# Where a graph and mixture-of-experts kernel keeps its result sums: a scratch tensor or the output itself

### What is the reference?

```python
def ffn(x, Wr, W1s, b1s, W2s, b2s, W1p, b1p, W2p, b2p):
    gelu = lambda t: jax.nn.gelu(t, approximate=False)
    shared = gelu(x @ W1s + b1s) @ W2s + b2s            # F = 1024
    rw = jax.nn.softmax(x @ Wr, axis=-1)
    topw, topi = jax.lax.top_k(rw, 2)
    topw = topw / jnp.sum(topw, axis=-1, keepdims=True)
    mask = jnp.sum(jax.nn.one_hot(topi, 8) * topw[..., None], axis=-2)
    h = gelu(jnp.einsum('bsd,edf->bsef', x, W1p) + b1p)
    priv = jnp.einsum('bsef,efd->bsed', h, W2p) + b2p
    return shared + jnp.einsum('bsed,bse->bsd', priv, mask)

x = x + gnn(layernorm(x), edges)
x = x + ffn(layernorm(x)[None], ...)[0]
```

### What does the change do?

The stores of the shared sums go to `out`, the last of them only as far as row N - 1 (the last step is half a step, with 106 rows). The routed scatters add to `out`, with a bound on the index: rows with a token number above N - 1 are skipped. The tensor `result_sums` and the copy at the end are gone.

```diff
-    acc_dram = nc.dram_tensor("result_sums", (NP + UT, D), f32).ap()
...
                 def sums_out(v):
                     sp.wait_ge(sh.s_yd, v + 2)
                     n = len(tiles(v))
-                    sp.dma_start(acc_dram[v * UT:v * UT + n * P, :].rearrange("(h p) d -> p h d", p=P), x1[:, v % XRING, 0:n, :]).then_inc(s_acc[v % XRING], 16)
+                    if n == 2:
+                        sp.dma_start(out[v * UT:v * UT + n * P, :].rearrange("(h p) d -> p h d", p=P), x1[:, v % XRING, 0:n, :]).then_inc(s_acc[v % XRING], 16)
+                    else:
+                        sp.dma_start(out[v * UT:N, :], x1[0:N - v * UT, v % XRING, 0, :]).then_inc(s_acc[v % XRING], 16)
...
                         for h in range(2):
-                            pool.indirect_dma_start(out=acc_dram, out_offset=bass.IndirectOffsetOnAxis(ap=meta[:, h, 0:1].bitcast(u32), axis=0),
-                                                    in_=ysb[:, h, :], in_offset=None, compute_op=ALU.add).then_inc(s_st, 16)
+                            pool.indirect_dma_start(out=out, out_offset=bass.IndirectOffsetOnAxis(ap=meta[:, h, 0:1].bitcast(u32), axis=0),
+                                                    in_=ysb[:, h, :], in_offset=None, bounds_check=N - 1, oob_is_err=False, compute_op=ALU.add).then_inc(s_st, 16)
...
                 sp.wait_ge(s_done, end + 1)
                 sp.sem_inc(s_mark, 1)
-                whole = N // P
-                sp.dma_start(out[0:whole * P, :].rearrange("(p r) d -> p (r d)", p=P), acc_dram[0:whole * P, :].rearrange("(p r) d -> p (r d)", p=P)).then_inc(s_out, 16)
-                sp.dma_start(out[whole * P:N, :], acc_dram[whole * P:N, :]).then_inc(s_out, 16)
-                sp.wait_ge(s_out, 32)
```

### Where does the old version spend its time?

How to read it: one execution, slowest core, us unless ns; L and a number is a source line. 1 busy time by engine, 2 the same in 40 slices (tenths; PEclk the granted TensorE clock), 3 DMA queues, 4 the chain that set the end, 5 groups by cost and what they waited for, 6 DMA issues and landing times. The chain is left out here.

```text
span 2189.7 us, 59507 instructions
## 1 busy us (share of the span) xinstructions
PE 1950.5 (89%) x25363; PEld 1862.2 (85%) x25363; DVE 1359.9 (62%) x2715; ACT 1027.5 (47%) x1938; POOL 361.9 (17%) x322
## 2 busy tenths in 40 slices
PE   1487999999999995599999999986999999999994
PEld 1376999999999995499999999986999999999994
DVE  6856999999999992244444444444444445454442
ACT  2664555555555551243433434334554555555552
POOL 4100000000000000011212212125222332232221
PEclk9998999999999998799999999978999999999997
DMA  8134555555555557999898888514223332332225
GB/s 266 38 119 149 237 237 237 237 237 237 237 237 237 237 244 248 375 399 359 339 336 324 332 323 336 214 39 114 43 43 85 79 83 47 78 82 44 43 46 139
DMA packets 108554, 423.58 MB, mean 193 GB/s; under 512 B 23497, under 2 KB 80345, under 8 KB 89309
## 3 DMA queue, kind: packets, MB, share of 16 engines
q1 hardware_dynamic: 80797, 372.01, 44.1%
q0 software_dynamic: 26432, 47.57, 10.0%
q10 hardware_dynamic: 1120, 0.97, 0.2%
HBM read 222.52 MB, written 204.38 MB: 195 GB/s over the span
## 5 line engine op out<-in xcount | busy, mean ns | idle before, releaser
L772 ACT ACTIVATE adj<-psum,evict_scale 128x784 f32<-128x784 f32 x392 | 338.0, 912 | 323.5 <-PE psum L819 323.0
L819 PE MATMUL psum<-key_weight,eq_low 128*128 128x98 f16 x6272 | 344.8, 213 | 20.5 <-DVE key_weight L683 20.4
L819 PEld LDWEIGHTS psum<-key_weight,eq_low 128*128 128x128 f16 x6272 | 317.6, 99 | 49.7 <-issue 24.3
L683 DVE TENSOR_TENSOR key_weight<-eq_high,weights 128x3136 f16<-128x3136 f16 x196 | 350.1, 1786 | 0.0
L971 PE MATMUL psum<-w_parts,h_parts_routed 128*128 128x256 f32 x2544 | 325.3, 289 | 15.6 <-DVE h_parts_routed L989 15.6
L971 PEld LDWEIGHTS psum<-w_parts,h_parts_routed 128*128 128x128 f32 x2544 | 315.6, 196 | 17.0 <-DVE h_parts_routed L989 17.0
L960 PE MATMUL psum<-x_parts_routed,w_parts 128*128 128x256 f32 x2544 | 316.3, 285 | 2.7 <-DVE x_parts_routed L1616 2.7
L851 PE MATMUL psum<-adj,g 128*64 128x128 f32 x4802 | 314.4, 277 | 0.0
L960 PEld LDWEIGHTS psum<-x_parts_routed,w_parts 128*128 128x128 f32 x2544 | 311.2, 193 | 3.3 <-DVE x_parts_routed L1616 3.3
L851 PEld LDWEIGHTS psum<-adj,g 128*64 128x64 f32 x4802 | 279.2, 138 | 6.2
L989 DVE TENSOR_TENSOR h_parts_routed<-gelu_out_routed,h_parts_routed 128x512 fp32r<-128x512 f32 x212 | 146.3, 693 | 217.9 <-ACT h_parts_routed L983 217.8
(11 more groups left out here) (282 smaller groups left out, 1907.5 us busy)
## 6 DMA issues: line engine op xcount, KB each, us to landing
adjacency<-adj SPq DMA_DIRECT2D x49, 3136.0 KB, 10.7
adj<-adjacency SPq DMA_DIRECT2D x49, 1600.0 KB, 10.2
adj<-adjacency SPq DMA_DIRECT2D x49, 1536.0 KB, 7.2
xin<-expert_rows SPq DMA_DIRECT2D x54, 260.0 KB
x<-in_x_dram SPq DMA_DIRECT2D x24, 256.0 KB, 10.5
result_sums<-x SPq DMA_DIRECT2D x24, 256.0 KB, 3.1
raw_up<-in_L_ffn_W1p_dram POOLq DMA_DIRECT2D x6, 1024.0 KB, 5.5
raw_down<-in_L_ffn_W2p_dram POOLq DMA_DIRECT2D x6, 1024.0 KB, 8.5
```

The costliest lines, as they stand in the source:

```text
L683: v.tensor_tensor(KW[b][:, :, :, :, :], eqhi[b][:, :, :, :].unsqueeze(1).broadcast_to([P, 4, g8, NB, 2]), w, ALU.mult).then_inc(s_key, 1)
L772: act.activation(o, sums_of.rearrange("p b (k h) -> p h b k", h=NB), ACT.Copy, scale=evs[:, :]).then_inc(s_ev, 1)
L819: last = pe.matmul(o, eqlo[b][:, q, :, r], KW[b][:, 2 * w:2 * w + 2, q, :, r], start=(w == 0), stop=(w == 1))
```

### How fast was the old version?

| what | value |
|---|---|
| time, median of 3 (lowest to highest) | 2190.05 us (2187.74 to 2192.66) |
| the profiled execution: time, span | 2191.47 us, 2189.7 us |
| granted TensorE clock, mean | 0.964 of full |
| PE busy | 1950.5 us, 89% |
| DVE, ACT, POOL busy | 1359.9 us, 1027.5 us, 361.9 us |
| scatters into `result_sums` (L1524) | 106, median 1552 ns on POOL, 3.8 us from issue to landing |
| stores of the shared sums (L1108) | 25, the first issued at 944.8 us, the last at 1479.8 us |
| first and last scatter start | 1513.5 us, 2163.7 us |
| the copy at the end (L1550 and L1551) | issued at 2167.64 and 2168.31 us, 21.0 and 20.8 us to landing |
| PE, DVE, ACT and POOL busy from 2167.6 to 2189.7 us | 0.00 us |

### Faster or slower?

The edit saved 0.74% of the run time.

| | before | after |
|---|---|---|
| time, median (lowest to highest) | 2190.28 us (2187.74 to 2193.89), 6 runs | 2176.1 us (2169.91 to 2177.86), 6 runs |
| ratio, with 95% interval | | 0.9926 [0.9912, 0.9941] |
| profiled execution: span | 2189.7 us | 2173.2 us |
| PE, POOL busy | 1950.5 us, 361.9 us | 1951.3 us, 364.6 us |
| granted clock, mean | 0.964 | 0.963 |

The change is faster by 14.2 us of median, about 0.7%; the interval reaches from 12.9 to 19.3 us (2190.28 times 0.0059 and 0.0088). The ratio is not the quotient of the two medians, which is 0.9935; 0.9926 of the time before would be 16.2 us less. The two profiled spans differ by 16.5 us.

A forecast was written before the change was run, and what follows sets the result against it. TensorE was taken to set the pace until its last matmul, with a serial tail behind it. Removing the copy gave 2190.05 - 21.5 = 2168.6 us; with 0.4 us allowed for the bound, 2169 us was predicted, range 2165 to 2177 us.

The forecast's parts named there:

- the copy at the end: After the last scatter: two copies of the sums into the output, all engines idle meanwhile; removing them takes 21.5 us off.
- the closing work: From the copy's landing at 2189.1 us to the span's end: 0.6 us, kept after the last scatter's landing.
- margin of 0.4 us for the bound on the index: In the tail's two scatters: 0.4 us allowed for what the bound costs both, a margin and not a reading.
- The other side of the forecast: Routed loop: bounded scatters take 3.2 us, not 1.55, costing 1.5 us in each of 53 units; about 2251 us; slower 0.08.
- what a slower scatter costs inside the loop: Routed loop: hidden while small, since each scatter may grow by about 0.9 us before TensorE waits.
- Counting the shared stores as zero: Stores of the shared sums: nearly the same bytes to another tensor, beside transfers that stay, so 0 us.

### Why was the prediction right in direction and range, and 7 us off its point?

The prediction said 2169 us, range 2165 to 2177 us; it was 2176.1 us. The forecast gain was 21 us and the measured one 14.2 us.

**The main cause of the gain is that the copy at the end is gone, as the prediction had it.** No engine was busy while it ran. With the copy alone dropped from the old kernel, and stores and scatters as before, the time went from 2190.72 to 2173.64 us, a gain of 17.1 us; with everything changed but a copy of the same size put back it was 2190.28 us, ratio 0.9998 [0.9986, 1.0011].

**The term that failed was the closing work, put at 0.6 us.** The prediction took the time between the landing of the copy and the span's end as the closing that any end would have, and so had the span end 0.6 us after the last scatter's landing. The reading itself was 0.2 us too long: the landing times of the copy's two parts stood the wrong way round, and the part issued at 2168.31 us took 21.0 us, to 2189.3 us, 0.4 us before the end (the view of DMA issues of the kernel before, us to landing last):

```profile
out_dram<-result_sums SPq DMA_DIRECT2D x1, 106.0 KB, 21.0
```

The weightier error is that this was only what stuck out from under the copy. Where GpSimd leaves the block it has a DRAIN, an instruction of its sequencer that no busy time shows. It took 4.68 us, began at 2167.7 us, just when the copy was issued, and was over 17 us before the copy landed. With the copy gone it starts at 2168.3 us and ends the program at 2173.2 us. Counted from the start of the last scatter, the end came after 26.0 us before and after 8.9 us now: 17.2 us gained, not 21.5. From SyncE's last wait to the end it is 5.0 us where the forecast had 0.6, which is the missing 4.3 us within the rounding. Two runs show that it is this and not some other leftover: with a 64 KB transfer of 2.2 us added beside the DRAIN the changed kernel took 2174.21 us and ended 8.7 us after the start of the last scatter, so the transfer cost nothing; with GpSimd made to wait for the same transfer first it took 2177.16 us, 3.0 us more by the medians and 2.4 us more in the trace, with the DRAIN again 4.68 us long. That the time still fell inside the forecast range, 0.9 us from its upper end, is no merit of the closing term: the range had no DRAIN in it.

**The margin of 0.4 us for the bound on the index was not needed at the end.** The scatters take 1.552 us of median on POOL before and after, and land after 3.8 us. The other side of the forecast, scatters of 3.2 us each that stall every unit, did not come: TensorE waits once for the split rows of a unit, 1.7 us, where it waited 1.2 us before (and 1.7 us with the copy alone dropped), and in the last unit these rows are ready 1.8 us early as before. The prediction took what a slower scatter costs inside the loop as hidden, and that held on a small scale: VectorE's waits for landed scatters add up to 16.9 and 17.0 us in the two kernels that scatter to the scratch, and to 23.1 to 24.1 us in the four that scatter to the output with the bound, without a longer time. Which of the two, target or bound, does it was not tried.

**Counting the shared stores as zero held for the time, but not for the last store.** By the median they still land in 3.0 us (3.1 before), and the run with everything but the end changed shows no cost. But SyncE waits 3.5 us for the last one in all four kernels with the new store, and 1.3 us in the two without. In three of the four this makes SyncE the last engine to leave the merged stage, by 0.6 to 0.7 us; in the fourth it stays hidden. That store changed its target, its number of rows (106 for 128) and its access pattern at once, so the reason stays open.

**What is left over is no more than the spread.** 2190.28 - 17.2 = 2173.1 us would be expected from the end alone; the median is 3 us above it. The runs of this kernel alone spread over 8 us (2169.91 to 2177.86), the interval of the ratio covers 17.2 us, and in the other set of runs the full change with the free transfer gained 16.5 us and the copy alone dropped 17.1 us. Nor do the traces point to a cost: the stages ahead of the merged one, which the change does not touch, end between 848.2 and 851.1 us in the six traces (848.9 before, 850.3 after), and the last scatter starts between 2159.97 and 2165.41 us. At most the 0.7 us of the last shared store can be named.

### What carries over to other kernels?

When a transfer at the very end is removed, do not subtract it whole: ask what else was running under it, and look for that among the sequencers' own instructions at the line where the block closes, since no busy time shows it. The trace before had it twice: GpSimd's DRAIN of 4.68 us under the copy, and one of 8.1 us at the end of the merged stage, which ended 1.2 us after every other engine was through. The new end is the later of the last landing with its closing and the slowest engine's DRAIN; here the last work was GpSimd's, and its DRAIN came behind it in full. The same reading in the other direction: here 2.2 us of transfer beside this DRAIN were free.

### What did the runs show of the hardware?

The DRAIN of GpSimd at the end of the program took 4677 to 4679 ns in all six traces, whether it followed the last scatter's landing at once or 2.4 us later; those of VectorE and SyncE beside it took 0.62 us and 7 ns. It is not one length for every block: at the ends of the three earlier stages GpSimd's DRAINs took 18.5 to 19.1 us, 7.4 to 9.6 us and 8.1 us in the same traces. What sets its length was not tried.

A row that the bound skips still costs a packet: 1068 rows of padding took 1.09 MB from GpSimd's DMA queue and none of its 26432 packets.

A scatter's time on POOL is not its time to landing: 1.55 us against 3.8 us. The Trainium skill ("Perfetto Trace Analysis", the section "DMA Instruction — SWDGE (GPSIMD)") says that the profiled end of such a DMA is the end of descriptor generation, not of the movement of the data. The trace agrees: after the change the last scatter ends on POOL at 2165.9 us and SyncE goes on only at 2168.2 us. The bound on the index, under which the rows of padding are skipped, changed neither median.
